# Residual stored with its feature halves apart, for the row shift ahead of a feed-forward

### What does this kernel compute?

```python
def shift_tokens(t):
    a, s = jnp.split(t, 2, -1)
    s = jnp.pad(s, ((0, 0), (1, 0), (0, 0)))[:, :-1]
    return jnp.concatenate([a, s], -1)

for i in range(DEPTH):                       # DEPTH = 6
    x = attn_layer(shift_tokens(x), Wqkv[i], q_scale[i], k_scale[i], Wo[i]) + x
    x = ffn_layer(shift_tokens(x), ln_g[i], ln_b[i], W1[i], b1[i], W2[i], b2[i]) + x
```

### What does the change do?

`xmid` and `f_shift` become parts of one buffer `mid` of 128 partitions x 4 x NT x 64: slot 0 has the first halves of the rows, slot 1 the second halves, slot 2 the second halves shifted by a token; slot 3 is used in the first attention layer alone. The first halves are no longer copied: statistics and normalisation read slots 0 and 2. In a slot, what a partition has of the four tiles lies side by side, 1 KB. The three transfers now move 112 partitions, 15 partitions, and one partition.

```diff
--- before.py
+++ after.py
@@ -157,9 +157,9 @@
         rrow = sb("rrow", [P, 2, 8])
         probsT = sb("probsT", [P, 2, 4, 2, P])
         oT = sb("oT", [P, PAIRS, SEQ])
-        xmid = sb("xmid", [P, NT, D])
+        mid = sb("mid", [P, 4, NT, D // 2])
+        xmid = mid[:, 0:2].rearrange("p h t d -> p t h d")
         stage_rows = sb("stage_rows", [P, NT, D])
-        f_shift = sb("f_shift", [P, NT, D])
         f_normT = sb("f_normT", [P, SEQ])
         gelu = sb("gelu", [P, FC, SEQ])
 
@@ -189,8 +189,8 @@
         a_rest = lies_in(kT, 2 * NT * D, 2, 2 * OPERAND * A_DH)
         a_maxT = lies_in(kT, 2 * NT * D + 4 * OPERAND * A_DH, SEQ, dt=BF16)
         a_parts = lies_in(kT, 2 * NT * D + 4 * OPERAND * A_DH + SEQ // 2, 2, 2, OPERAND * ROWS, dt=BF16)
-        a_yT = lies_in(f_shift, 0, SEQ)
-        a_proj = xmid
+        a_yT = lies_in(mid, NT * D, SEQ)
+        a_proj = lies_in(mid, 0, NT, D)
         wqkv_a_s = lies_in(xcur, 0, 3 * D)
         wproj_a_s = lies_in(xcur, 3 * D, D)
         bqkv_a_s = lies_in(f_normT, 0, 3 * D)
@@ -382,10 +382,10 @@
             def shift_rows(f):
 
                 sp.wait_ge(xmid_out, f + 1)
-                half = D // 2
-                sp.dma_start(f_shift[:, :, 0:half], xmid[:, :, 0:half]).then_inc(f_shift_in, 16)
-                sp.dma_start(f_shift[1:P, :, half:], xmid[0:P - 1, :, half:]).then_inc(f_shift_in, 16)
-                sp.dma_start(f_shift[0:1, 1:, half:], xmid[P - 1:P, 0:NT - 1, half:]).then_inc(f_shift_in, 16)
+                whole = P - 16
+                sp.dma_start(mid[1:whole + 1, 2], mid[0:whole, 1]).then_inc(f_shift_in, 16)
+                sp.dma_start(mid[whole + 1:P, 2], mid[whole:P - 1, 1]).then_inc(f_shift_in, 16)
+                sp.dma_start(mid[0:1, 2, 1:], mid[P - 1:P, 1, 0:NT - 1]).then_inc(f_shift_in, 16)
 
             def copy_rows(it, first, second):
 
@@ -909,15 +909,19 @@
                 dve.wait_ge(sum_out, 2 * g + j + 1)
                 dve.reciprocal(rrow[:, j], rowsum[:, j]).then_inc(recip_out, 1)
 
+            def shifted(t):
+                return mid[:, 0:3:2, t, :]
+
             def residual(f):
 
                 dve.wait_ge(wo_ps, f + 1)
-                dve.tensor_tensor(xmid[:], ffn_ps[:, 0, :].rearrange("p (t d) -> p t d", t=NT), XB[:, bass.ds((f & 3) * NT, NT), :], ALU.add).then_inc(xmid_out, 1)
+                dve.tensor_tensor(xmid, ffn_ps[:, 0, :].rearrange("p (t h d) -> p t h d", t=NT, h=2),
+                                  XB[:, bass.ds((f & 3) * NT, NT), :].rearrange("p t (h d) -> p t h d", h=2), ALU.add).then_inc(xmid_out, 1)
 
             def ffn_stats(f):
 
                 dve.wait_ge(f_shift_in, 16 * 3 * (f + 1))
-                norm_stats(lambda t: f_shift[:, t, :], f, f_stats, f_meanvar, f_eps)
+                norm_stats(shifted, f, f_stats, f_meanvar, f_eps)
 
             def ffn_product(f, c):
 
@@ -928,11 +932,11 @@
 
             def ffn_store(f):
                 dve.wait_ge(w2_ps, f + 1)
-                dve.tensor_tensor(XB[:, bass.ds((f & 3) * NT, NT), :], ffn_ps[:, 0, :].rearrange("p (t d) -> p t d", t=NT),
-                                  xmid[:], ALU.add).then_inc(ffn_stored, 1)
+                dve.tensor_tensor(XB[:, bass.ds((f & 3) * NT, NT), :].rearrange("p t (h d) -> p t h d", h=2),
+                                  ffn_ps[:, 0, :].rearrange("p (t h d) -> p t h d", t=NT, h=2), xmid, ALU.add).then_inc(ffn_stored, 1)
 
             def ffn_normed(f):
-                norm_rows(lambda t: f_shift[:, t, :], lambda t: f_norm[:, t, :], f, f_rstd, f_normed)
+                norm_rows(shifted, lambda t: f_norm[:, t, :].rearrange("p (h d) -> p h d", h=2), f, f_rstd, f_normed)
 
             def sequence(it, first=False, last=False):
 
@@ -996,7 +1000,7 @@
 
             dve.memset(v_odd[0:WIN, 0, :], 0.0).then_inc(setup_b, 1)
             dve.memset(kT[:, :, 0:WIN], 0.0).then_inc(setup_b, 1)
-            dve.memset(f_shift[0:1, 0, D // 2:], 0.0).then_inc(setup_b, 1)
+            dve.memset(mid[0:1, 2, 0, :], 0.0).then_inc(setup_b, 1)
             root_residue(0, 0)
             for j in range(2):
                 rotated(0, 0, j)
```

### What did one profiled run look like?

One profiled execution on the slowest core, in us unless ns is written; L12 is line 12 of the kernel. 1 busy time (PEld: TensorE's weight loads), 2 busy tenths in 40 slices (PEclk: granted clock), 3 DMA queues, 4 the chain that ended last, 5 costly groups with the idle time before them and its releaser, 6 DMA issues.

```text
span 2218.9 us, 57710 instructions
## 1 busy us (share of the span) xinstructions
PE 1891.3 (85%) x21376; PEld 1446.2 (65%) x21376; DVE 1740.4 (78%) x3113; ACT 1650.5 (74%) x3063; POOL 1075.3 (48%) x653
## 2 busy tenths in 40 slices
PE   5889876989798898789887988987898988889983
PEld 3455434767676776677666777766776776777762
DVE  6688649988788888778887888887787788888853
ACT  4667646888787787778877887877787778778860
POOL 3533215654554545645555554555454555455530
PEclk7899978999899999999999999999999998999996
DMA  2000001111211111111112111021111121110110
GB/s 73 2 3 1 26 25 41 35 45 29 62 33 47 48 31 61 33 48 41 38 37 63 33 47 48 25 67 32 45 44 37 37 59 38 40 55 21 42 35 24
DMA packets 59091, 86.04 MB, mean 39 GB/s; under 512 B 30456, under 2 KB 37944, under 8 KB 58808
## 3 DMA queue, kind: packets, MB, share of 16 engines
q1 hardware_dynamic: 58808, 81.89, 12.6%
HBM read 20.08 MB, written 2.10 MB: 10 GB/s over the span
## 4 chain that ended last, share of the span: by engine, by line
PE 46%; issue 15%; DVE 11%; ACT 6%; SPq 2%; DMA 1%; DVEq 0%; ACTq 0%; POOL 0%; POOLq 0%
PE ffn_ps L1630 7%; PE score_ps L1616 6%; PE turn_ps L1599 5%; PE proj_ps L1559 5%; PE turn_ps L1574 5%; PE proj_ps L1560 4%; PE proj_ps L1561 4%; PE ffn_ps L1657 3%; PE turn_ps L1583 3%; PE ffn_ps L1663 3%; DVE ready L889 2%; DVE turned L874 2%; SPq L388 1%; DVE probs L899 1%; PE score_ps L1610 1%
## 5 line engine op out<-in xcount | busy, mean ns | idle before, releaser
L563 POOL TENSOR_TENSOR unit<-unit,table 128x1024 f32<-128x1024 f32 x192 | 507.2, 2662 | 474.1 <-ACT squares L1173 345.4
L568 POOL TENSOR_TENSOR probs<-probs,rrow 128x512 f32<-128x512 f32 x192 | 365.2, 1902 | 225.9 <-DVE rrow L910 225.8
L1574 PE MATMUL turn_ps<-ident,ready 128*128 128x128 f32 x1536 | 235.4, 279 | 155.4 <-ACT q_diag L1207 73.3
L1574 PEld LDWEIGHTS turn_ps<-ident,ready 128*128 128x128 f32 x1536 | 183.8, 143 | 223.3 <-issue 157.7
L1559 PE MATMUL proj_ps<-wqkv_hi,shift_lo 128*128 128x512 f32 x576 | 312.4, 542 | 17.8 <-ACT unit L1166 11.9
L889 DVE TENSOR_TENSOR ready<-turned,rnorm 128x1024 f32<-128x1024 f32 x192 | 243.8, 1280 | 90.8 <-PE turn_ps L1574 86.3
L1166 ACT ACTIVATE unit<-proj_ps 128x512 f32<-128x512 f32 x384 | 230.3, 600 | 26.1 <-PE proj_ps L1561 15.6
L1222 ACT ACTIVATE probsT<-turn_ps 64x512 f32<-64x512 f32 x384 | 227.3, 592 | 17.4 <-PE turn_ps L1583 13.2
L1560 PE MATMUL proj_ps<-wqkv_lo,shift_hi 128*128 128x512 f32 x576 | 236.1, 410 | 0.0
L880 DVE TENSOR_TENSOR turned<-turned,unit 128x1024 f32<-128x1024 f32 x192 | 233.4, 1216 | 2.1 <-POOL unit L563 2.1
L1561 PE MATMUL proj_ps<-wqkv_hi,shift_hi 128*128 128x512 f32 x576 | 234.3, 407 | 0.0
(11 more groups left out here) (149 smaller groups left out, 4059.4 us busy)
## 6 DMA issues: line engine op xcount, KB each, us to landing
v_odd<-v_even SPq DMA_DIRECT2D x96, 384.0 KB, 3.5
v_odd<-v_even SPq DMA_DIRECT2D x72, 128.0 KB, 3.4
xcur<-XB SPq DMA_DIRECT2D x23, 256.0 KB, 3.6
gelu<-in_wqkv SPq DMA_DIRECT2D x14, 256.0 KB, 3.4
wo_s<-in_wo SPq DMA_DIRECT2D x6, 512.0 KB, 3.4
gelu<-in_wqkv SPq DMA_DIRECT2D x6, 512.0 KB, 3.7
f_shift<-xmid SPq DMA_DIRECT2D x24, 128.0 KB
f_shift<-xmid SPq DMA_DIRECT2D x24, 127.0 KB
```

The source lines that it names most:

```text
L563: pool.tensor_tensor(qk_rows(s, j), qk_rows(s, j), heads(row, H), ALU.mult).then_inc(own_out, 1)
L568: pool.tensor_tensor(probs[:, j], probs[:, j], each(rrow[:, j], 2 * WIN), ALU.mult).then_inc(probs_out, 1)
L1574: ins = pe.transpose(turn_ps[:, j, m * P:(m + 1) * P], ready[:, c, pair, :].rearrange("p h d -> p (h d)"), ident[:])
```

### What were the times without the change?

| | |
|---|---|
| time, median of 3 | 2213.83 us (2212.83 to 2215.93) |
| the profiled execution | 2220.71 us, its span 2218.9 us |
| PE busy | 1891.3 us (85%) |
| DVE busy | 1740.4 us (78%) |
| ACT busy | 1650.5 us (74%) |
| POOL busy | 1075.3 us (48%) |
| the DMA queue that SyncE issues to | 58808 packets, 81.89 MB, 12.6% of 16 engines |
| packets under 512 B | 30456 of 59091 |
| DVE idle before the statistics of `f_shift` (L627) | 145.7 us in 24 waits |
| PE idle before the transposes of `f_norm` (L1638) | 62.3 us in 19 waits |

### Did it help?

Faster: a run takes 7.0% less time than it did.

The kernel after takes 2058.84 us (2056.13 to 2061.43, 4 executions) against 2214.57 us (2212.83 to 2215.93) of the kernel before: a ratio of 0.9297, 95% interval 0.9281 to 0.9313, or 155.7 us less. The profiled execution after took 2060.21 us, with a span of 2058.4 us.

The account below looks back on a forecast made before the run. VectorE's wait for the shifted rows was taken to bound the feed-forward; 4.2 us in each of 23 sequences and 5 us in the last, 97 + 5 = 102 us, gave 2112 us, range 2083 to 2150.

Parts of the forecast that it names:

- Step 1: VectorE's wait before the feed-forward statistics: the whole feed-forward hangs on it, 5.89 us of 10.2 us after the residual.
- Step 2: Third copy's issue, 6.48 us: its queue is full of 1,023 small pieces; after, three issues of about 0.6 us each.
- Step 3: Last shift copy lands 3.4 us after issue, 5.4 us earlier than before; 0.5 us of VectorE's wait is left.
- Step 4: Of the 5.4 us, 4.2 us reach the end in each of 23 loop sequences, as VectorE is itself full.
- The bounds that I had from TensorE: TensorE around the wait: 5.0 us of pause and about 1.8 us of slow clock bound the gain.
- The rival: Five vector passes pay for 64-element pieces while the wait stays: 1 us more per sequence, 2238 us; chance of slower 0.03.

### Why was the prediction right in its direction and too small?

I forecast 102 us less: 4.2 us in each of 23 passes and 5 us in the last. Measured were 155.7 us less.

**The main cause.** The copy that shifts the second halves by a partition had 127 partitions, and in the pass that was read it kept about one of sixteen DMA engines busy (a share of 0.07 to 0.08), at 16 to 18 GB/s, for some 7 us; VectorE waited for it in all 24 passes. The change cuts it into 112 and 15 partitions. With that cut alone, in the old layout and with all 1,023 pieces of 256 bytes, the kernel took 2068.85 us against 2217.07 us; with the new layout and its 128 pieces of 1 KB, but uncut, 2180.15 us; with the copy of the first halves left out and nothing else, 2209.3 us. The cut is worth 148 us by itself, the layout 37 us by itself, and the two overlap: once the copy is cut, the layout adds 7 to 10 us (2068.85 to 2058.84; 7.5 us by the gains, as the kernel before itself took 2214.57 us beside the one and 2217.07 beside the other).

**Step 1, that VectorE's wait for the shifted rows is what the change removes: right.** Before, the statistics of the feed-forward began 10.2 us after the residual, 5.9 us of it an idle wait of VectorE; after, 4.3 us and no wait. With the old copies all made but not waited for, so that the feed-forward works on unshifted rows, the kernel took 2096.73 us, 120.3 us less than before.

**Step 2, that the queue was full of 1,023 small pieces: wrong.** I took the 6.48 us that the last issue needed for the sign of too many pieces. With all 1,023 of them, but the 127 partitions cut, the last issue took 0.74 us; with the first halves left out, and so half of the pieces, it still took 6.49 us. What held it was the 508 pieces lined up at one engine. The error did not cost time in the sum, as both readings let the hold go, but it credits the wrong part of the change: who makes the pieces larger and leaves the 127 alone keeps nearly four fifths of the loss (121.3 of 155.7 us).

**Step 3, the landing: a term of the sum mis-sized.** I expected the last copy 3.4 us after its issue, as copies of whole rows of v took, and 0.5 us of VectorE's wait left. The copies of 112, 15 and 1 rows landed 2.1, 2.1 and 1.7 us after theirs, before VectorE was done with its other work. Nothing of the 5.9 us was left but in the last pass, where VectorE has no other work and stood for 3.3 us. That is at most 0.5 us a pass, 12 us in 24.

**Step 4, that only 4.2 us a pass would reach the end: wrong, and the main miss.** I argued that VectorE, busy 11.9 of 12 us behind its wait, would not let every pause of TensorE close, and took 5.4 us down to 4.2 without a row for the size of that step. In the 18 passes that do not cross a layer change the interval fell from 73.5 to 67.2 us, 6.3 us a pass, VectorE's whole wait (5.9 us in the mean of the 23 passes ahead of the last) and 0.4 us more; with the wait alone taken away it was 67.3 us. Seen from TensorE, 107.0 of the 148.8 us gained between the first and the last shift are idle time, and 41.8 us are matmuls that ran faster: after its pauses the granted clock was 0.85, between the levels of 1.2 and 2.4 GHz, and in the same stretch after it is 1.00. The bounds that I had from TensorE, 5.0 us of pauses and 1.8 us of slow clock, were nearly reached: 4.7 and 1.8 us a pass. (That the second fits so well is luck: 1.8 us is 0.15 of 12 us, but TensorE worked only 7.75 us of these 12, which gives 1.1 us, and the 41.8 us come from whole passes.) So much came back where the wait went whole. Where it was only shortened, less did: with the copy of 127 partitions kept in the new layout VectorE waited 45.6 us less in 24 passes and the kernel took 32 to 39 us less; with only the first halves' copy left out it waited 18.6 us less and the kernel took 3 to 13 us less. TensorE's granted clock stayed at 0.95 in both, against 0.96 before and 0.99 after; what kept the rest back stays open. With 6.3 us in 18 passes this alone makes 113.6 us where I had 76.

**A step that the prediction did not have: the transfers behind in the queue.** At each of the 5 layer changes the load of the last weight piece stood behind the copies, and ScalarE waited 9.7 us for it; after the change 3.4 us. Those passes fell from 81.4 to 74.4 us, 7.0 us each, 35.2 us in all where I had 21. With the copies of before not waited for they stayed at 81.6 us; with the load put ahead of the copies as well, they fell to 71.0 us and the whole kernel to 2037.21 us. So in these five passes it was the held queue, and not VectorE's wait alone, that set the time. By the two traces the sum is 113.6 + 35.2 + 6.5 in the last pass = 155.3 us. That it meets the measured 155.7 us so closely is chance: the two traced executions lie 160.5 us apart, with 5.2 us ahead of the first shift that nothing explains.

**The rival, that vector passes over pieces of 64 elements cost more, did not come true:** VectorE's work between the first and the last shift was 1394.8 us before and 1392.4 us after.

### What carries over to other kernels?

Before one makes the pieces of a slow DMA larger, look at the DMA share while only it runs: a share near 1/16 hints that it sits on one engine. Here a cut of 127 partitions into 112, which 16 divides, and 15 was worth 148 us, and fewer, larger pieces without it 37 us; no other cut was run. Do not discount the wait of a nearly full engine that others wait for: taken away whole it came back whole here, but shortened by 19 us in all it brought 8, and shortened by 46 us it brought 37. And what lies behind a slow transfer in the same queue has its own bill, to be read pass by pass and not from the mean. Two waits that stand side by side show little or nothing when one is removed, so test them both ways.

### What did the runs show of the hardware?

- A copy of 127 partitions in pieces of 256 bytes, from SBUF to SBUF, ran at 16 to 18 GB/s with a DMA share of 0.07 to 0.08, about one engine of sixteen. With pieces of 1 KB the statistics that need the same 127 KB began 8.4 us after the residual; with pieces of 256 bytes, and as many issues ahead, 9.5 us.
- An issue of one partition (three pieces) took 6.48 us where 508 pieces were under way on one engine, 1.20 us (0.53 to 2.04 in 24 passes) behind 127 pieces of 1 KB on one engine, and 0.74 us behind 1,020 pieces that were spread.
- The issue of 15 partitions of 1 KB took longer, 0.85 us, than that of 112, 0.52 us, and than that of one, 0.55 us. No run here tells why.
